# Attention with four PSUM banks for scores and two for key products, and scores six groups ahead

### Which function is being tuned?

```python
qkv = x @ qkv_w.T + qkv_b                         # split in q, k, v of 16 heads x 8
att = q @ k.T / sqrt(8); att = softmax(causal(att))
x = layernorm(x + (att @ v) @ out_w.T + out_b)
w, idx = top_k(softmax(x @ Wg.T), 2)              # weights of the two, normed to sum 1
y = sum over the two of w * ((silu(x @ W1.T) * (x @ W3.T)) @ W2.T)
x = layernorm(x + y)
```

### Which lines change?

The scores of a group of four heads now fill four banks in one step, with the four heads' matmuls next to one another, and VectorE takes their maxima in two reductions with one signal behind both. Key products have two banks: they are made for two heads at a time, and exponentials and masks follow by halves. Scores run six groups ahead instead of seven, so the joining of the maxima moves from group 0 to group 1 of a visit; the low halves of the split (`take_low`) move with it from group 0 to group 1, behind the joining, and the choice of experts is spread otherwise. GpSimd instead of ScalarE fills the key rows of `dense` at the start. `probs` is wider by 128 columns for each head, so that a mask of a half is one instruction over both blocks.

```diff
--- before.py
+++ after.py
@@ -27,7 +27,8 @@
 TAKEN = -3.0e38
 EPS = 1e-5
 ROW = D + TOPK
-LAG = 7
+LAG = 6
+LOW_STEP = 1
 PAIRS = 2
 V_AT = HEAD_DIM + 1
 V_WIDE = V_AT + QUAD
@@ -82,7 +83,7 @@
         neg_max = sb("neg_max", [P, HEADS, BLOCKS + 1])
         parts = sb("parts", [P, BLOCKS, HEADS, 2], F32R)
         shift_t = sb("shift_t", [2 * HEADS, L], F32R)
-        probs = sb("probs", [P, GROUPS, GROUP, L + P])
+        probs = sb("probs", [P, GROUPS, GROUP, 2 * L])
         out_t = sb("out_t", [P, PAIRS, L])
         raw = sb("raw", [P, HEADS, 2, HEAD_DIM + 1])
         rsum = sb("rsum", [P, HEADS, 2, 1])
@@ -94,8 +95,8 @@
         hit = sb("hit_b", [P, 2, BLOCKS, E])
         rest = sb("rest_b", [P, BLOCKS, E])
 
-        ps_s = ctx.enter_context(nc.psum_tensor("ps_s", [P, 2, 512], F32))
-        ps_st = ctx.enter_context(nc.psum_tensor("ps_st", [P, GROUP, 512], F32))
+        ps_s = ctx.enter_context(nc.psum_tensor("ps_s", [P, GROUP, 512], F32))
+        ps_st = ctx.enter_context(nc.psum_tensor("ps_st", [P, 2, 512], F32))
         ps_o = ctx.enter_context(nc.psum_tensor("ps_o", [P, 512], F32))
         ps_m = ctx.enter_context(nc.psum_tensor("ps_m", [P, 512], F32))
 
@@ -178,7 +179,7 @@
                     wait_landed(sp, dense_landed, b + 1, DENSE_LOADS)
                     sp.dma_start(dense_rows[(b + 3) % 2], split[:].rearrange("p s t -> p (s t)").bitcast(F32)).then_inc(
                         rows_written[(b + 3) % 2], 16)
-                    wait(sp, st_done, b - 1, GROUPS, GROUPS - 1)
+                    wait(sp, st_done, b - 1, 2 * GROUPS, 2 * GROUPS - 1)
                     if b + 3 < DENSE_RING:
                         sp.wait_ge(q_cleared, b + 4)
                         sp.wait_ge(k_cleared, b + 4)
@@ -213,6 +214,11 @@
         @block.gpsimd
         def _(pool):
             pool.memset(zeros[:], 0.0).then_inc(zeroed, 1)
+            pool.wait_ge(zeroed, 1)
+            pool.wait_ge(table_loaded, 16)
+            for p in range(DENSE_RING):
+                pool.tensor_scalar(dense[:, p, :, 1, :], zeros[:].rearrange("p (g t) -> p g t", g=GROUPS), ones_rows, None,
+                                   ALU.add).then_inc(k_cleared, 1)
             pool.memset(v_ext[:], 0.0).then_inc(zeroed, 1)
             pool.wait_ge(zeroed, 2)
             pool.memset(v_ext[:, :, :, :, V_AT + HEAD_DIM:V_AT + HEAD_DIM + 1], 1.0).then_inc(zeroed, 1)
@@ -227,10 +233,12 @@
                                            rsum[:].to_broadcast([P, HEADS, 2, HEAD_DIM]), ALU.mult).then_inc(
                             heads_ready, 1)
                     if has(b):
-                        wait(pool, exp_done, b, GROUPS, g)
-                        for part in (probs[:, g, :, 0:P], probs[:, g, :, L:L + P]):
+                        for half in range(2):
+                            wait(pool, exp_done, b, 2 * GROUPS, 2 * g + half)
+                            part = probs[:, g, 2 * half:2 * half + 2, :].rearrange("p j (c t) -> p (j c) t", t=L)[
+                                :, :, 0:P]
                             last = pool.affine_select(out=part, in_=part, compare_op=ALU.is_ge, fill=0.0, base=0,
-                                                      pattern=[[0, GROUP], [1, P]], channel_multiplier=-1)
+                                                      pattern=[[0, 2 * BLOCKS], [1, P]], channel_multiplier=-1)
                         last.then_inc(masked, 1)
                     if g == 0 and has(b - 2):
                         wait(pool, mv_ready, b - 2)
@@ -253,11 +261,6 @@
         def _(act):
             act.dma_start(cst[:], consts).then_inc(table_loaded, 16)
             act.wait_ge(first_loaded, 16 * FIRST_LOADS)
-            act.wait_ge(table_loaded, 16)
-            act.wait_ge(zeroed, 1)
-            for p in range(DENSE_RING):
-                act.activation(dense[:, p, :, 1, :], zeros[:].rearrange("p (g t) -> p g t", g=GROUPS), ACT.Identity,
-                               bias=ones_rows).then_inc(k_cleared, 1)
 
             def take_split(b):
                 wait(act, split_made, b)
@@ -300,21 +303,26 @@
                 wait(act, project_made, b - 1)
                 act.activation(heads_t[:], ps_m[:, 0:L], ACT.Copy).then_inc(mixed_taken, 1)
 
+            def exponentials(b, g, half):
+                wait(act, st_done, b, 2 * GROUPS, 2 * g + half)
+                wait(act, pv_done, b - 1, PAIRS, g // 2)
+                act.activation(probs[:, g, 2 * half:2 * half + 2, 0:L + P], ps_st[:, :, 0:L + P], ACT.Exp,
+                               scale=float(HEAD_DIM) ** -0.5).then_inc(exp_done, 1)
+
             for b in range(FIRST, LAST):
                 for g in range(GROUPS):
                     if g == 2 and has(b + 1):
                         take_shift(b + 1)
                     if has(b):
-                        wait(act, st_done, b, GROUPS, g)
-                        wait(act, pv_done, b - 1, PAIRS, g // 2)
-                        act.activation(probs[:, g, :, :], ps_st[:, :, 0:L + P], ACT.Exp,
-                                       scale=float(HEAD_DIM) ** -0.5).then_inc(exp_done, 1)
+                        exponentials(b, g, 0)
+                    if g == 2 and has(b - 1):
+                        take_heads(b - 1)
+                    if has(b):
+                        exponentials(b, g, 1)
                     if g == 0 and has(b + 3):
                         take_split(b + 3)
                     if g == 1 and has(b - 1):
                         take_out(b - 1, 1)
-                    if g == 2 and has(b - 1):
-                        take_heads(b - 1)
                     if g == 2 and has(b + 1):
                         take_values(b + 1)
                     if g == 3 and has(b):
@@ -342,8 +350,8 @@
                 v.tensor_copy(wo_sb[:, D:], ps_st[:, 1, 0:E])
                 v.tensor_copy(bias_logits[:], ps_st[:, 1, E:2 * E]).then_inc(router_step, 1)
                 dve.wait_ge(router_step, 5)
-                v.tensor_tensor(bias_logits[:], bias_logits[:], ps_st[:, 2, D:D + E], ALU.add)
-                v.tensor_tensor(bo_sb[:], bo_sb[:], ps_st[:, 2, 0:D].rearrange("p (o d) -> p o d", o=1).to_broadcast(
+                v.tensor_tensor(bias_logits[:], bias_logits[:], ps_st[:, 0, D:D + E], ALU.add)
+                v.tensor_tensor(bo_sb[:], bo_sb[:], ps_st[:, 0, 0:D].rearrange("p (o d) -> p o d", o=1).to_broadcast(
                     [P, BLOCKS, D]), ALU.add).then_inc(router_step, 1)
 
             numbers = less_8.rearrange("p (o e) -> p o e", o=1).to_broadcast([P, BLOCKS, E])
@@ -356,17 +364,18 @@
                                                   split[:, high, :].bitcast(F32), ALU.add, ALU.subtract)
                 last.then_inc(split_taken, 1)
 
-            def row_max(b, h, piece):
-                wait(dve, s_done, b, 2 * GROUPS, 2 * h + piece)
-                if h == 0 and piece == 0:
+            def row_max(b, h):
+                wait(dve, s_done, b, GROUPS, h)
+                if h == 0:
                     wait(dve, parts_ready, b - 1)
-                at = h * GROUP + 2 * piece
-                v.tensor_reduce(out=neg_max[:, at:at + 2, :],
-                                in_=ps_s[:, :, 0:L + P].rearrange("p b (c t) -> p b c t", t=P), axis=AX.X, op=ALU.max,
-                                negate=True).then_inc(max_done, 1)
+                for j in range(0, GROUP, 2):
+                    last = v.tensor_reduce(out=neg_max[:, h * GROUP + j:h * GROUP + j + 2, :],
+                                           in_=ps_s[:, j:j + 2, 0:L + P].rearrange("p b (c t) -> p b c t", t=P),
+                                           axis=AX.X, op=ALU.max, negate=True)
+                last.then_inc(max_done, 1)
 
             def make_parts(b):
-                wait(dve, max_done, b, 2 * GROUPS, 2 * GROUPS - 1)
+                wait(dve, max_done, b, GROUPS, GROUPS - 1)
                 v.tensor_tensor(neg_max[:, :, 1], neg_max[:, :, 0], neg_max[:, :, 1], ALU.min).then_inc(joined, 1)
                 wait(dve, joined, b)
                 wait(dve, shift_turned, b - 1)
@@ -427,27 +436,22 @@
                     last = v.scalar_tensor_tensor(rest[:], hit[:, 0, :, :], TAKEN, lg, ALU.mult, ALU.add)
                 last.then_inc(choice_step[step], 1)
 
-            CHOICES = [[[], []], [[0, 1], []], [[2, 3], [4]], [[5, 6], [7, 8]]]
+            CHOICES = [[], [], [0, 1, 2, 3, 4], [5, 6, 7, 8]]
 
             for b in range(FIRST, LAST):
                 for g in range(GROUPS):
                     sb_, h = scores_at(b, g)
                     if has(sb_):
-                        row_max(sb_, h, 0)
+                        row_max(sb_, h)
                     if g == 0 and has(b - 2):
                         take_project(b - 2)
+                    if h == GROUPS - 1 and has(sb_):
+                        make_parts(sb_)
+                    if g == LOW_STEP and has(b + 3):
+                        take_low(b + 3)
                     if g == 3 and has(b - 1):
```

(59 more changed lines are left out.)

### What does the profiler show before the change?

The page is one execution under the profiler, slowest core; times in us unless marked ns, Lnnn a source line. Parts: engine busy times, 40 slices in busy tenths (PEclk is TensorE's granted clock), DMA queues, the critical chain, the costliest instruction groups (busy, mean ns, idle before and its releaser), DMA issues. The chain is left out here.

```text
span 1031.5 us, 22595 instructions
## 1 busy us (share of the span) xinstructions
PE 858.6 (83%) x7690; PEld 621.5 (60%) x7690; DVE 655.3 (64%) x1757; ACT 488.9 (47%) x1025; POOL 520.2 (50%) x699
## 2 busy tenths in 40 slices
PE   3689989898888898888887247898989889879697
PEld 2355555555555555555555216897978778879543
DVE  4445776787777777777765894564646546555344
ACT  2034554555555555555546663343434334334346
POOL 1023444444444545444446306777777777777500
PEclk9999988999999999999989567998989999998989
DMA  4112332324323233233220481111211111112386
GB/s 161 55 65 89 110 119 79 118 80 131 104 95 131 94 105 113 92 124 101 96 68 16 168 166 40 52 53 54 54 53 53 53 52 53 53 52 53 73 265 193
DMA packets 72364, 95.03 MB, mean 92 GB/s; under 512 B 10080, under 2 KB 50784, under 8 KB 72000
## 3 DMA queue, kind: packets, MB, share of 16 engines
q1 hardware_dynamic: 63408, 75.26, 23.0%
q0 software_dynamic: 8704, 17.98, 6.6%
q10 hardware_dynamic: 144, 0.35, 0.1%
HBM read 57.31 MB, written 35.19 MB: 90 GB/s over the span
## 5 line engine op out<-in xcount | busy, mean ns | idle before, releaser
L364 DVE TENSOR_REDUCE neg_max<-ps_s 128x6 f32<-128x768 f32 x256 | 243.8, 952 | 138.8 <-PE ps_s L535 138.8
L232 POOL TENSOR_SCALAR_AFFINE_SELECT probs<-probs 128x512 f32<-128x512 f32 x256 | 156.8, 637 | 228.4 <-ACT probs L310 228.4
L310 ACT ACTIVATE probs<-ps_st 128x1536 f32<-128x1536 f32 x128 | 185.8, 1452 | 81.9 <-PE ps_st L548 81.3
L1051 POOL DMA_INDIRECT xg<-x_rows,pairs x136 | 132.1, 971 | 79.7 <-POOLq L637 38.6
L1058 POOL DMA_INDIRECT picked_rows<-rows_out,pairs x136 | 134.5, 989 | 45.6 <-issue 37.2
L531 PE MATMUL ps_s<-dense 32*128 32x256 f32 x512 | 106.5, 408 | 49.3 <-DVE neg_max L364 46.1
L531 PEld LDWEIGHTS ps_s<-dense 32*128 32x128 f32 x512 | 52.7, 196 | 113.0 <-DVE neg_max L364 74.3
L1190 PE MATMUL ps_y<-w_sb,h_t 128*128 (+1 forms) x816 | 116.8, 280 | 1.5 <-DVE h_t L1120 1.5
L1120 DVE COPY h_t<-ps_h 128x384 f32<-128x384 f32 x136 | 75.9, 558 | 63.7 <-PE ps_h L1197 63.7
L565 PE MATMUL ps_o<-probs,v_ext 128*32 128x256 f32 (+1 forms) x2048 | 115.7, 348 | 0.0
L1190 PEld LDWEIGHTS ps_y<-w_sb,h_t 128*128 128x128 f32 (+1 forms) x816 | 111.5, 196 | 2.2 <-issue 1.9
(11 more groups left out here) (182 smaller groups left out, 1522.0 us busy)
## 6 DMA issues: line engine op xcount, KB each, us to landing
dense_rows<-split SPq DMA_DIRECT2D x32, 512.0 KB, 2.7
dense<-dense_rows SPq DMA_DIRECT2D x64, 256.0 KB
dense<-dense_rows SPq DMA_DIRECT2D x64, 128.0 KB
pick<-picked_rows SPq DMA_DIRECT2D x16, 512.0 KB, 5.0
x_rows<-y_all SPq DMA_DIRECT2D x8, 520.0 KB, 6.9
xt_sb<-xt SPq DMA_DIRECT2D x32, 128.0 KB, 2.5
x_sb<-x SPq DMA_DIRECT2D x32, 128.0 KB, 2.5
out<-normal SPq DMA_DIRECT2D x16, 256.0 KB, 2.8
```

The source lines that it names most:

```text
L232: last = pool.affine_select(out=part, in_=part, compare_op=ALU.is_ge, fill=0.0, base=0, pattern=[[0, GROUP], [1, P]], channel_multiplier=-1)
L310: act.activation(probs[:, g, :, :], ps_st[:, :, 0:L + P], ACT.Exp, scale=float(HEAD_DIM) ** -0.5).then_inc(exp_done, 1)
L364: v.tensor_reduce(out=neg_max[:, at:at + 2, :], in_=ps_s[:, :, 0:L + P].rearrange("p b (c t) -> p b c t", t=P), axis=AX.X, op=ALU.max, neg ...
L1051: pool.indirect_dma_start(out=xg[:, s % ROWS_IN, :], out_offset=None, in_=x1_rows, in_offset=bass.IndirectOffsetOnAxis(ap=pairs[:, s, 0:1] ...
```

### How long did it take before?

| | before |
|---|---|
| median of 3 runs | 1027.11 us (1018.48 to 1029.65) |
| profiled execution | 1033.27 us, span 1031.5 us |
| PE busy | 858.6 us, 83% |
| DVE busy | 655.3 us, 64% |
| ACT busy | 488.9 us, 47% |
| POOL busy | 520.2 us, 50% |
| mean granted TensorE clock | 0.943 of full speed |
| attention in its steady part, 130 to 350 us: PE, DVE, ACT, POOL busy | 197.3, 165.8, 122.2, 104.0 of 220 us |

### Faster or slower?

The kernel now needs 11.1% more time.

The changed kernel takes 1138.5 us (median of 10 runs, 1131.93 to 1146.87) against 1027.89 us before: a ratio of 1.111 with a 95% interval of 1.106 to 1.116 from runs made side by side (the quotient of the two medians is 1.108). It is slower by 111 us, where 58 were forecast.

What follows compares the result with a forecast made beforehand. The prediction took the loop through DRAM, lengthened by the later low halves, as the bound: 61 us more over about 29 sequences, about 3 us given back at the end, for 1085 us, range 1055 to 1110.

Steps and rivals of the forecast that it cites:

- The loop through DRAM sets the period: Steady part: the loop of split write, shift and key products, lengthened by later low halves, bounds the period instead of TensorE.
- The DRAM part: Steady loop, from write of the low halves to the next key products: stays at 10.2 to 11.0 us.
- From products to write 7.2 us instead of 4.7: Steady loop, from key products to write of the low halves: about 7.2 us instead of 4.7.
- The terms of that sum: Products to write: 2.8 products, projection, split; 1.0 scores; 1.9 maxima; 0.7 joining; 0.9 low halves; about 7.2 us.
- A period of 17.4 to 18.2 us, 61 us in all: Steady part: some 2.1 us more per sequence over about 29 sequences adds 61 us.
- The ends: Start and end: the last three sequences, splitting nothing, give back about 3 us; GpSimd's key-row filling moves about 1 us.
- Scores of four row groups side by side save TensorE some 0.4 us a group: TensorE's scores: perhaps 0.4 us saved a group, while half exponentials and split products cost some back.
- The prediction's case for the other side: Round trips shorten or hide, TensorE sets period near 14.7 us, kernel about 995 us; faster by over 1% had chance 0.10.

### Why the prediction had the direction right and the size too small

**The main cause.** The change makes the low halves of the split (the low parts of a later sequence's queries and keys) one group later. SyncE's program issues the shift of the next sequence only behind the write of that split and the reads of it, the key products wait for the shift, and the next low halves come behind the key products: a loop that before closed in 15.7 us and now takes 20.0 us (median). With only the low halves put back early the kernel took 1038.28 us, with only the shift moved to another queue 1029.48 us, against 1138.50 with the change and 1027.89 before; with the low halves moved late in the old kernel, all its banks kept, it took 1154.72 us.

**The loop through DRAM sets the period: right.** The prediction read from the trace that TensorE's nearly full queue and the loop through DRAM were two limits close together, and that the change would make the loop the one that counts. The wait of the key products for the shift rows grew from 4.4 to 47.2 us (100 to 510 us of the span).

**The DRAM part, from the write of the split to the key products, stays at 10.2 to 11.0 us: right.** It is 10.92 us in one period of the changed kernel (312.10 to 323.02), with a median of 10.67 over 27 periods, and 10.98 us in a period of the run with 22 unread matmuls in TensorE's wait.

**From products to write 7.2 us instead of 4.7: the step that failed.** It measured 9.43 us (323.02 to 332.45), with a median of 9.36 over 27 periods. The terms of that sum (2.8 for products, projection and split, 1.0 for scores, 1.9 for maxima, 0.7 for joining them, 0.9 for the low halves) add up to 7.3, and as pieces at full clock they were sized about right. But the wait that the forecast opened lowers the clock of what follows it: after a wait of 2.97 us the granted clock was 0.50 for about 6 us. The projection took 1.27 us instead of 0.73, the split 2.08 instead of 1.13, the scores with their masks 1.67 (0.69 + 0.98) instead of 1.06 (0.45 + 0.61), in a stretch with a granted clock of 0.69. With 22 unread matmuls in the wait the same stretch took 7.11 us at a clock of 1.00 (median 7.12), and the whole kernel 1099.49 us instead of 1138.50, which lies inside the forecast range of 1055 to 1110. The forecast put the lower clock at nothing. It is worth 39 of the 111 us by that run, and probably more, since the clock still fell in some of its periods (0.95 over 130 to 350 us).

**A period of 17.4 to 18.2 us, 61 us in all: too small by the same term.** From the third write to the last, 29 periods, the mean went from 16.44 to 19.91 us, together 100.6 us. In the run with the unread matmuls the shortest period was 17.39 us and the median 18.23. The 61 us were counted from a period of 15.7 us, the median before; from the mean of 16.44, which holds some periods of 19 to 21 us, a period of 17.8 us would have given about 40 us. So by luck the starting point made the miss some 20 us smaller.

**The ends: small, partly wrong.** The last sequences were to give back 3 us. From the last write to the end it is 514.9 us before and 523.4 us after, 8.5 us more; from 40 to 80 us after that write the clock is 0.54 in the changed kernel and 0.70 before. The third write comes 6.7 us earlier (33.17 instead of 39.86). No run shows why the two ends moved so. These two and the 100.6 us make the 102.4 us by which the spans of the two profiled executions differ. GpSimd takes 11.45 us to fill the key rows, but the first write of a split comes at 10.51 us instead of 11.73: no harm, as forecast.

**Scores of four row groups side by side save TensorE some 0.4 us a group: the saving is there, but the halved key products take most of it back.** The prediction's case for the other side had TensorE set a period of 14.7 us. With the loop cut, by moving the shift to ScalarE's queue, the median period is 16.1 us, and the kernel is 0.4% slower than before (0.05 to 0.7%). In that run, from 130 to 350 us, the matmuls of the scores are busy 68.3 us instead of 112.2, but those of the key products 66.0 instead of 34.4: four matmuls for two heads take as long as eight for four heads did.

Key products in the kernel before and in the run with the shift on ScalarE's queue:

```profile
305.52 0.45 PE L548 MATMUL ps_st<-dense 32*128 32x256 f32 x8
```

```profile
321.86 0.44 PE L551 MATMUL ps_st<-dense 32*128 32x256 f32 x4
```

The halves also wait: their weight loads stand 55.3 us for exponentials from 130 to 530 us. That the two banks set the period of 16.1 us was not tried by itself.

Waits of the run with the shift on ScalarE's queue, 130 to 530 us (total, times, longest):

```profile
PEld ps_st L551 <- ACT probs L299: 55.3, 100, 1.3
```

### What carries over to other kernels?

Follow a transfer's queue backwards as well as its data: here the shift hung on the low halves of a later sequence through nothing but the order in which one engine issues both, and a second queue removed 109 of the 111 us. Before an operation is moved later, close every loop that runs through it and sum the loop, not the engines. And when a forecast opens a wait on TensorE in each period, as the 3 us here, price the work behind the wait from rows at the lower clock too, or fill the wait.

### What did the hardware show that was not expected?

TensorE's last matmul ended at 320.05 us; the granted clock was 1.00 until 322.10 and 0.50 from there, and it stayed at 0.50 through about 6 us of dense work from 323.02 on. Useless matmuls (2.56 us of them in a wait of 3 us) brought the granted clock in attention from 0.83 to 0.95 and the kernel from 1138.50 to 1099.49 us. In some periods the clock fell even so, and the periods of that run lie between 17.39 and 22.37 us.
